# Keys-first order of projections, own values weighed in column strips, masks built on GpSimd, and a tail without a mean

## The edit

- The order of projections becomes key 0, 1, 2, 3 and then value 1, 2, 3, own output. The own attention runs along keys 0 to 3 and values 1 and 2, and a step turns its probabilities one matrix half later. A second list, `load_order`, gives the order of loads, which is no longer that of use in the loop.
- Own values are weighed for two key/value heads at once. The padded values are the weights (32 columns), the turned probabilities stream, and the output is already turned. The sums come from the exponentials' accumulators. Their inverses are turned, spread over the heads with a matmul, and multiplied in on VectorE.
- The identity and causal masks are made by GpSimd. Copies of the projected keys go from VectorE to ScalarE. Biases are made one per group inside the loop, and the 4 sign matrices are loaded in four parts.
- The last group's output is accumulated in two column halves. The last rows are turned without taking the mean off; the summed sign matrices have their row mean taken off in its place. Dummy matmuls: 12 instead of 9 at the start, 1 instead of 6 at the end.
- In the first stage and around the last groups, the order of split halves on ScalarE and VectorE follows the new order of use.

```diff
-WARM_START, WARM_ROWS, WARM_QUERY, WARM_END = 9, 4, 2, 6
+WSTEPS = NK + 1
+WARM_START, WARM_ROWS, WARM_QUERY, WARM_END = 12, 4, 2, 1
...
-    order = [("own_kv", 0), ("own_q", 0), ("value", 0), ("key", 0), ("key", 1), ("value", 1), ("key", 2), ("value", 2)]
-    order += [("key", 3), ("own_out", 0), ("value", 3), ("key", 4), ("value", 4)]
+    order = [("own_kv", 0), ("own_q", 0), ("value", 0), ("key", 0), ("key", 1), ("key", 2), ("key", 3)]
+    order += [("value", 1), ("value", 2), ("value", 3), ("own_out", 0), ("key", 4), ("value", 4)]
...
+def load_order():
+    order = [m for m in MATRICES[:NUMBER[("query", 0)]]]
+    for i in range(NG):
+        fill = FILL.get(i, [])
+        order += [("query", i)] * (i != 1) + [m for m in fill if m[0] == "value" and m[1] == NG - 2]
+        order += ([("out", i - 1)] if i >= 2 else []) + [m for m in fill if m[0] == "key"]
+        order += [("value", 5), ("query", 1), ("out", 0)] if i == 0 else [("value", NG - 1)] if i == NG - 1 else []
+    order.remove(("out", NG - 2))
+    return order + [("out", NG - 2), ("out", NG - 1)]
...
+                def load_bases(o):
+                    sp.dma_start(bases[:, o], d["bases"].rearrange("p (k c n) -> p k c n", k=NK, c=DC)[:, :, o, :]).then_inc(s_bases[o], 16)
                 sp.dma_start(x[:], d["x"]).then_inc(s_x, 16)
-                sp.dma_start(const[:, 0:P], d["const"][:, 0:P]).then_inc(s_ident, 16)
-                sp.dma_start(const[:, 2 * P:], d["const"][:, 2 * P:]).then_inc(s_const, 16)
-                for m in range(NM):
+                for m in LOADED:
                     load_matrix(m)
                     matrix = MATRICES[m]
+                    if matrix == ("own_kv", 0):
+                        sp.dma_start(const[:], d["const"][:, 2 * P:]).then_inc(s_const, 16)
                     if matrix == ("own_q", 0):
                         sp.dma_start(ctx[:].rearrange(flat), d["ctxT"]).then_inc(s_ctx, 16)
-                    if matrix == ("value", 0):
-                        sp.dma_start(const[:, P:2 * P], d["const"][:, P:2 * P]).then_inc(s_causal, 16)
-                    if matrix == ("value", 2):
+                    if matrix == ("key", 1):
+                        sp.dma_start(mask[:], d["mask"]).then_inc(s_mask, 16)
+                    if matrix == ("key", 4):
                         sp.dma_start(lnw[:], d["lnw"]).then_inc(s_lnw, 16)
-                        sp.dma_start(mask[:], d["mask"]).then_inc(s_mask, 16)
-                    if matrix == ("key", 3):
+                    if matrix == ("value", 4):
                         sp.wait_ge(s_kturn, 2)
                         sp.wait_ge(s_qturn, 4)
-                        for i in range(POS):
-                            load_pos(i)
-                    if matrix == ("value", 4):
+                        load_pos(0)
                         sp.wait_ge(s_score, SKV)
-                        sp.dma_start(alphas[:], d["alphas"]).then_inc(s_ffn, 16)
-                        sp.dma_start(bases[:].rearrange("p k c n -> p (k c n)"), d["bases"]).then_inc(s_ffn, 16)
-                    if matrix[0] == "query" and POS <= matrix[1] + 1 < NG:
+                        sp.dma_start(alphas[:], d["alphas"]).then_inc(s_alphas, 16)
+                        load_bases(0)
+                    if matrix in BASES_BEHIND:
+                        load_bases(BASES_BEHIND[matrix])
...
+                nc.gpsimd.memset(ident[:], 1.0).then_inc(s_ident, 1)
+                pool.wait_ge(s_ident, 1)
+                nc.gpsimd.affine_select(ident[:], ident[:], [[-1, P]], ALU.is_equal, 0.0, base=0, channel_multiplier=1).then_inc(s_ident, 1)
                 nc.gpsimd.memset(eps_pow[:], -0.5).then_inc(s_fill, 1)
+                nc.gpsimd.memset(causal[:], 0.0).then_inc(s_zero, 1)
+                pool.wait_ge(s_zero, 1)
+                nc.gpsimd.affine_select(causal[:], causal[:], [[-1, P]], ALU.is_ge, MASKED, base=0, channel_multiplier=1).then_inc(s_causal, 1)
                 pool.wait_ge(s_fill, 1)
                 power(rstd[:, 0:1], var_eps[:, 0:1], s_ln[0], 3, s_rstd[0])
+                pool.wait_ge(s_ident, 2)
+                pool.wait_ge(s_rturn, 1)
+                nc.gpsimd.tensor_copy(spread.rearrange("h (n i) -> h n i", i=HD), identF[0:SH, 0:SH].unsqueeze(2).to_broadcast([SH, SH, HD])).then_inc(s_heads, 1)
                 power(rstd[:, 1:2], var_eps[:, 1:2], s_ln[1], 4, s_rstd[1])
                 power(rms[:], mean_square[:], s_ln[1], 7, s_rms)
-                power(rstd[:, 2:3], var_eps[:, 2:3], s_ln[2], 7, s_rstd[2])
+                power(rstd[:, 2:3], var_eps[:, 2:3], s_ln[2], 6, s_rstd[2])
...
+                def kT_out(g):
+                    m = NUMBER[("key", g)]
+                    act.wait_ge(s_used, m + 1)
+                    nc.scalar.activation(kT[:, place_of(g), :], projection_bank(m), ACT.Copy).then_inc(s_kTout, 1)
...
+                def own_attn_out():
+                    dve.wait_ge(s_pv, PAIRS)
+                    dve.wait_ge(s_inverse, 1)
+                    for half in range(2):
+                        nc.vector.tensor_tensor(xT[:].rearrange(flat)[:, COLS[half]], weighedPS[:, COLS[half]], attn[:, COLS[half]], ALU.mult).then_inc(s_attn, 1)
...
+                    if terms[-1] == NK - 1:
+                        dve.wait_ge(s_w, WSTEPS * o + NK)
+                        nc.vector.tensor_scalar(row, row, float(D), total, ALU.mult, ALU.subtract).then_inc(s_w, 1)
...
                     bias_max(i - 1)
-                    if i == 1:
-                        kT_out(5)
-                        sum_weights(2)
-                    if i == 3:
-                        kT_out(6)
-                    if i == 5:
-                        kT_out(7)
+                    make_bias(i)
...
+                lo(("out", NG - 2), 0)
                 heads_lo(NG - 2)
+                lo(("out", NG - 2), 1)
                 inverse_sums(NG - 1)
                 normalise(NG - 1)
+                lo(("out", NG - 1), 0)
                 for half in range(2):
                     last_probsT_out(half)
-                lo(("out", NG - 1), 0)
                 lo(("out", NG - 1), 1)
                 for half in range(2):
                     last_heads_lo(half)
 
-                dve.wait_ge(s_used, NM)
+                dve.wait_ge(s_used, NUMBER[("out", NG - 2)] + 1)
                 dve.wait_ge(s_resid, 1)
-                nc.vector.scalar_tensor_tensor(x1[:], outPS, 1.0, x[:], ALU.mult, ALU.add, accum_out=rowsum[:]).then_inc(s_ln[2], 1)
-                dve.wait_ge(s_ln[2], 1)
-                nc.vector.tensor_scalar(mean[:], rowsum[:], 1.0 / D, None, ALU.mult).then_inc(s_ln[2], 1)
-                dve.wait_ge(s_ln[2], 2)
+                nc.vector.tensor_tensor(x[:], outPS, x[:], ALU.add).then_inc(s_resid, 1)
+                dve.wait_ge(s_resid, 2)
                 for half in range(2):
-                    nc.vector.tensor_scalar(attn[:, COLS[half]], x1[:, COLS[half]], mean[:], None, ALU.subtract).then_inc(s_ln[2], 1)
-                row_stats(2, x1[:], 4)
-                for part, chunks in enumerate(HALF_CHUNKS):
+                    dve.wait_ge(s_lout, half + 1)
+                    nc.vector.tensor_tensor(x1[:, COLS[half]], lastOutPS[half], x[:, COLS[half]], ALU.add).then_inc(s_ln[2], 1)
+                    dve.wait_ge(s_ln[2], 2 * half + 1)
+                    nc.vector.bn_stats(stats[:, 2 + half, :], x1[:, COLS[half]]).then_inc(s_ln[2], 1)
+                def last_rows_lo(part):
+                    chunks = HALF_CHUNKS[part]
                     dve.wait_ge(s_lhi, part + 1)
                     nc.vector.tensor_tensor(lastT_lo[:, chunks.start:chunks.stop].rearrange(flat), lastTurnPS[part], lastT_hi[:, chunks.start:chunks.stop].rearrange(flat).bitcast(F32), ALU.subtract).then_inc(s_llo, 1)
+                last_rows_lo(0)
+                dve.wait_ge(s_ln[2], 4)
+                nc.vector.bn_aggr(meanvar[:, 2, :], stats[:, 2:4, :].rearrange(flat)).then_inc(s_ln[2], 1)
+                dve.wait_ge(s_ln[2], 5)
+                nc.vector.tensor_scalar(var_eps[:, 2:3], meanvar[:, 2, 1:2], EPS, None, ALU.add).then_inc(s_ln[2], 1)
+                last_rows_lo(1)
...
-                def own_weigh(j):
-
-                    pe.wait_ge(s_pT, j + 1)
-                    if j == 0:
+                def own_weigh(c):
+                    pe.wait_ge(s_pT, 2 * c + 2)
+                    if c == 0:
                         pe.wait_ge(s_kvcopy, 1)
-                        pe.wait_ge(s_ones, 1)
-                    if j == SKV // 2:
-                        pe.wait_ge(s_qT, 2)
-                    half, first = j // (SKV // 2), j % (SKV // 2) * REP
-                    for r in range(REP):
-                        ins = nc.tensor.matmul(weighedPS[half][:, (first + r) * VW:(first + r + 1) * VW], probsT[:, j % 2, r * P:(r + 1) * P], vones[:, j, :], start=True, stop=True)
+                    for h in range(2):
+                        for t in range(DC):
```

(79 more changed lines are left out.)

## What the kernel has to compute

```python
x = x + L0_attn(layernorm(x))            # 32 heads of 16, 8 key/value heads, rotary, causal
x = x + L0_xattn(layernorm(x), ctx)      # RMS norm * ln_weight, then 32 heads of 128 over the context:
    # score = (x Wq)(ctx Wk)^T + position_bias, masked softmax, times (ctx Wv), times Wout,
    # plus its own input hidden_states
x = x + layernorm(x) @ sum_k(alphas[k] * bases[k]).T   # 4 sign matrices of 512 x 512, int8
```

## The kernel as it stood

| | before |
|---|---|
| time, median of 3 | 170.4 us |
| time of the profiled execution | 171.12 us |
| span of the slowest core in it | 169.3 us (the eight cores: 165.9 to 169.3) |
| TensorE (PE) busy | 161.2 us, 95% |
| VectorE (DVE) busy | 119.3 us, 70% |
| ScalarE (ACT) busy | 73.9 us, 44% |
| GpSimd (POOL) busy | 3.0 us, 2% |
| DMA | 40.73 MB, mean 241 GB/s |

### Its profile

One profiled execution on the slowest core, in us unless ns is written; L12 is line 12 of the kernel. 1 busy time (PEld: TensorE's weight loads), 2 busy tenths in 40 slices (PEclk: granted clock), 3 DMA queues, 4 the chain that ended last, 5 costly groups with the idle time before them and its releaser, 6 DMA issues.

```text
span 169.3 us, 2841 instructions; the slowest of 8 cores (165.9 to 169.3 us)
## 1 busy us (share of the span) xinstructions
PE 161.2 (95%) x1114; PEld 142.3 (84%) x1114; DVE 119.3 (70%) x195; ACT 73.9 (44%) x168; POOL 3.0 (2%) x9
## 2 busy tenths in 40 slices
PE   7779987999999999999999999999999999999993
PEld 7655487989989769899999999888999999976883
DVE  1242808987978596989985988961955778785772
ACT  3101437837644501354339329464273181919110
POOL 0100000000000003000000000000000000000010
PEclk9999999999999999999999999999999999999999
DMA  3799999999969969998996966999967953000001
GB/s 85 168 298 325 319 343 327 340 331 353 352 240 298 317 236 317 294 360 275 260 285 255 288 273 244 259 271 332 345 197 238 343 219 163 2 0 0 4 0 62
DMA packets 8077, 40.73 MB, mean 241 GB/s; under 512 B 1280, under 2 KB 1792, under 8 KB 3840
## 3 DMA queue, kind: packets, MB, share of 16 engines
q1 hardware_dynamic: 8064, 40.55, 72.7%
HBM read 40.28 MB, written 0.26 MB: 239 GB/s over the span
## 4 chain that ended last, share of the span: by engine, by line
PE 61%; DMA 15%; DVE 11%; SPq 4%; ACT 4%; issue 3%; ACTq 0%; DVEq 0%
PE psum L717 22%; DMA raw<-in_key 8%; DMA raw<-in_out 7%; PE psum L697 5%; PE psum L699 5%; PE psum L698 5%; DVE split_lo L411 4%; PE psum L707 4%; PE psum L682 3%; PE psum L837 3%; SPq L226 3%; PE psum L794 3%; PE psum L875 3%; DVE probs L430 2%; ACT split_hi L286 1%
## 5 line engine op out<-in xcount | busy, mean ns | idle before, releaser
L411 DVE TENSOR_TENSOR split_lo<-raw,split_hi 128x1024 fp32r<-128x1024 f32 x28 | 33.9, 1219 | 5.1 <-ACT split_hi L286 5.1
L286 ACT ACTIVATE split_hi<-raw 128x1024 fp32r<-128x1024 f32 x28 | 29.0, 1048 | 5.5 <-DMA raw<-in_out 3.0
L717 PE MATMUL psum<-ctx,raw 128*128 128x128 f32 x256 | 30.9, 276 | 0.6 <-DMA raw<-in_key 0.6
L717 PEld LDWEIGHTS psum<-ctx,raw 128*128 128x128 f32 x256 | 29.7, 192 | 0.9 <-DMA raw<-in_key 0.8
L717 PE MATMUL psum<-xT,raw 128*128 128x128 f32 x256 | 29.9, 275 | 0.0
L717 PEld LDWEIGHTS psum<-xT,raw 128*128 128x128 f32 x256 | 29.4, 192 | 0.2
L313 ACT ACTIVATE xprobs<-xprobs,xnmax 128x128 f32<-128x128 f32 x32 | 12.5, 391 | 29.9 <-DVE xnmax L467 29.9
L295 ACT ACTIVATE probs<-probs,nmax 128x128 f32<-128x128 f32 x32 | 10.2, 390 | 12.0 <-DVE nmax L432 12.0
L697 PE MATMUL psum<-split_hi,head_hi 128*128 128x512 f32 x28 | 12.5, 446 | 0.0
L707 PE MATMUL psum<-raw,xT 128*128 128x512 f32 (+1 forms) x24 | 9.3, 529 | 2.0 <-DMA raw<-in_own_q 1.1
L699 PE MATMUL psum<-split_hi,head_lo 128*128 128x512 f32 x28 | 11.0, 394 | 0.0
(11 more groups left out here) (114 smaller groups left out, 244.0 us busy)
## 6 DMA issues: line engine op xcount, KB each, us to landing
raw<-in_key SPq DMA_DIRECT2D x8, 1024.0 KB, 15.3
raw<-in_query SPq DMA_DIRECT2D x8, 1024.0 KB, 7.1
raw<-in_out SPq DMA_DIRECT2D x8, 1024.0 KB, 7.7
raw<-in_value SPq DMA_DIRECT2D x7, 1024.0 KB, 11.0
pos<-in_pos SPq DMA_DIRECT2D x8, 256.0 KB, 13.5
raw<-in_own_q SPq DMA_DIRECT2D x2, 512.0 KB, 9.9
raw<-in_value SPq DMA_DIRECT2D x2, 512.0 KB, 11.5
raw<-in_own_out SPq DMA_DIRECT2D x1, 1024.0 KB, 18.3
```

The source lines that it names most:

```text
L286: nc.scalar.activation(half_of(split_hi, PLACE[m] % SPLIT, half), half_of(raw, m % RAW, half), ACT.Copy).then_inc(s_hi, 1)
L411: nc.vector.tensor_tensor(half_of(split_lo, PLACE[m] % SPLIT, half), half_of(raw, m % RAW, half), half_of(split_hi, PLACE[m] % SPLIT, half ...
L717: ins = nc.tensor.matmul(dst[:, h * P:(h + 1) * P], weights, rows[:, c, :], start=c == 0, stop=c == DC - 1)
```

## On the chip

The kernel now needs 4.6% less time.

The kernel after takes 162.42 us (median of four runs, 162.22 to 162.72), the kernel before 170.42 us. The ratio is 0.9537, 95% interval 0.9518 to 0.9556: 8.0 us or 4.6% faster. The range had been 162.8 to 168.0 us.

A forecast was written before the change was run, and what follows sets the result against it. TensorE was taken to set the time, from the first key matrix's landing to the last projection, plus the tail: 170.4 - 0.6 - 3.7 + 0.5 - 0.3 - 1.4 = 164.9 us, 8 in 10 between 162.8 and 168.0.

The forecast's parts named there:

- the start: Before the first key matrix: earlier own_kv issue and 128 KB less to load ahead take 0.6 us off.
- the waits of the own stage: Own attention: key copies moving from VectorE to ScalarE shrink early waits, net of new ones, 0.3 us off.
- own stage as a whole: Own attention: 3.7 us gained by weighing, 0.5 us lost on turned sums, 0.3 us off for waits.
- tail: After the last projection: matmuls start 0.9 us behind it instead of 2.3 us, 1.4 us gained.
- loop over the groups: From first query matrix to last output projection: no gain or loss entered in the sum.
- Weighing in strips: Own attention: four strips side by side cut weighing from 6.4 to an estimated 2.7 us, 3.7 us gained.
- The price of turned sums: Own attention: turning sums 0.1 us and spreading inverses 0.9 us, less 0.48 us for turned rows, 0.5 us lost.
- The feared slowdown: Group loop: VectorE's biases hold TensorE 0.6 us a group over seven; with strips not side by side, 172 us; slower 0.04.

## Review

### Why the forecast had the direction right and the size too small

The change was forecast to gain 5.5 us and gained 8.0 us, so the time fell just below the range. The main cause is TensorE work: the own attention's values are now weighed in four column strips of the array at once, 0.57 us for 16 instructions, four times, 2.3 us, where the kernel before took 0.81 to 0.92 us a step for eight steps, 6.8 us. That is 4.5 of the 8.0 us. With all products put in one strip the kernel took 167.59 us and not 162.42 us, and the 16 instructions 1.86 us. Because TensorE does not stand still in that stage, the 5.2 us came out whole, and only 2.8 us of the gain were left. What the forecast had too small are two other parts: the start, forecast at 0.6 us and measured at 1.4 to 2.0 us, and the waits of the own stage, forecast at 0.3 us and measured at 1.4 us.

Term by term, in microseconds gained:

| part | forecast | measured |
|---|---|---|
| start: loads and masks | 0.6 | 1.4 by medians, 2.0 by ratio (that part alone, on the kernel before) |
| own stage as a whole | 3.5 | 5.3 (traces: 48.15 to 42.81) |
| tail | 1.4 | 1.3 (traces: 8.0 to 6.7) |
| loop over the groups | 0 | 0 (90.55 to 90.60) |

- **The start: the size was wrong, and the step that failed is "I take 0.6 us off".** It counted issue times and bytes on one core. The time is that of the slowest of eight, and before the change the cores began their first key matrix between 19.7 and 22.6 us. The weights of the own keys and values (own_kv) kept TensorE waiting for 0 us on two cores and up to 2.3 us on another; the slowest core waited 1.0 us for them, 1.1 us for the own query weights and 0.6 us for the key matrix. With own_kv issued right behind x and the masks made by GpSimd, and nothing else changed, the first key matrix began at 19.4 to 20.35 us and the time was 168.65 against 170.06 us. The earliest start moved by 0.3 us, the latest by 2.3 us. The forecast's figure is about right for the middle core of the traces (20.9 to 20.2 us in the kernel after), but the metric is the slowest. The profile of before showed it: core spans of 165.9 to 169.3 us with all clocks at full speed.
- **Weighing in strips: right, a little too careful.** Forecast was a fall from 6.4 to 2.7 us, measured one from 6.8 to 2.3 us. The 6.4 us took 0.80 us for each of the eight steps, and three of them take 0.92 us. One after another it was forecast at 7.2 us, and measured at 7.4 us.
- **The price of turned sums: too small.** Forecast was 0.5 us lost. Turning the sums took 0.26 us and spreading the inverses 1.08 us, for 0.44 us of turned rows saved, so 0.9 us. The forecast put 0.48 us for those rows, which is the chain's entry for a turn of probabilities. Each of the first three groups in strips costs another 0.14 us at the four turns that follow it (0.58 against 0.44 us); the fourth is followed by the turn of the sums. With the weighing and the waits these make 4.6 of the 5.3 us of the stage; the rest was not traced to one place.
- **The waits of the own stage: this step failed.** The forecast took 0.3 us net for the key copies' move to ScalarE and named no other cause. TensorE stood still for 1.4 us in the stage before (48.15 us long, 46.77 busy) and not at all after. With the new order, the later turn, the key copies on ScalarE, the later split halves and the later biases, and nothing else, the kernel before gained about 1.1 us (169.72 against 170.91 us), and its waits behind the own softmax were gone. Which of these does it was not separated. The kernel after with the values put back between the keys, key copies still on ScalarE, took 167.02 us, but it isn't a clean price of the order: it also put the split remainder of value matrix 1 ahead of a step's mask and maximum on VectorE, which the kernel before does not. VectorE then stood 3.9 to 5.7 us for ScalarE's split on every core, and TensorE 1.8 to 3.4 us for the softmax. A late load of that matrix added to it on three cores, by 1.6 us on the slowest. On five cores the granted clock fell too, to 0.63 in one stretch of 3 us on the slowest, so on part of the time to 1.2 GHz. The Trainium skill ("TensorE: Matmul & The Clock Gate", Part 1, What's actually happening) says that the gate sets the clock by how busy the array has been lately. On the slowest core the trace agrees: the clock fell behind 3.4 us of waits. Across the cores waiting alone does not order it: three cores waited 2.6 to 3.4 us in the stage and kept the clock, and three others waited 1.8 us and lost it. Why is open.
- **The parts are not a sum.** Put in without moving the biases, the same order with its later turn, copies and split halves made the kernel slower, 171.28 against 170.06 us, since four biases of 0.6 us each stood ahead of the norm that TensorE then waited 1.7 us for. With the biases moved as well it gained about 1.1 us.
- **The tail: right.** From the end of the last projection to the last VectorE operation it took 5.4 us before and 4.0 us after (154.0 to 158.04 us). It was not run by itself.
- **The loop: zero was right, but as a balance of two things that the forecast didn't see.** The last value matrix is now split, 2.80 us of matmuls in place of 3.44 us. TensorE then waits for VectorE near the end, 0.4 us: with that matrix whole again the time was 162.26 us, the same within these runs. The feared slowdown, VectorE late in each group by the biases, did not come: its busy time in the loop rose from 68.9 to 75.5 us of 90.6, and TensorE stood still for 0.4 us.

### What to carry to other kernels

Where the time is that of the slowest core, read the first waits on every core before putting a price on the start: one core waited 0.3 us for a load for which another waited 2.3 us. Small-output matmuls that stand on a full TensorE are worth turning round so that their outputs fall into different 32-column strips; count the added turns, and what the first turns behind them take longer, against it. On an engine that takes its work in program order, work that prepares data for later should not stand ahead of work that is needed now: one misplaced half of a value matrix on VectorE held the softmax of every core. When such an order is moved, move with it whatever then stands in front of the next wait, as the biases here.

### What the runs showed that had not been expected

- Four strips of 32 columns gave 3.3 times the rate in fp32 (1.86 to 0.57 us for 16 instructions), although each of these matmuls is two passes.
- With the values put back between the keys, a single wait of 1.8 us in the stage was followed by a mean granted clock of 0.57 to 0.75 from 33 to 36 us on cores 2, 4 and 6, while cores 1, 3 and 5 of the same execution, with 2.6 to 3.4 us of waits, stayed at 1.00.
- The same first loads left TensorE waiting for own_kv between 0 and 2.3 us on the eight cores of one execution, at full clock on all of them.
